# Attention scores made twice, by query and by key, with the row maxima spread through DRAM

**Profiler page.** How to read it: one execution, slowest core, us unless ns; L and a number is a source line. 1 busy time by engine, 2 the same in 40 slices (tenths; PEclk the granted TensorE clock), 3 DMA queues, 4 the chain that set the end, 5 groups by cost and what they waited for, 6 DMA issues and landing times.

```text
span 447.0 us, 8152 instructions
## 1 busy us (share of the span) xinstructions
PE 362.2 (81%) x2625; PEld 258.3 (58%) x2626; DVE 308.2 (69%) x730; ACT 207.1 (46%) x348; POOL 197.6 (44%) x282
## 2 busy tenths in 40 slices
PE   3579799898998998998988868999329999999500
PEld 2456476676765766766756544566318777778300
DVE  2278978989979789899798727996104445445357
ACT  2057757668568577685696713111004333333100
POOL 3324334333533342435232201377734666666643
PEclk9889999999999999999999979999859999999855
DMA  7040011404104104042075422422233444443097
GB/s 219 0 126 2 6 44 42 125 1 118 48 0 117 47 26 140 0 139 76 1 223 178 133 79 92 156 83 105 101 125 107 127 141 126 131 118 121 1 302 262
DMA packets 46394, 44.58 MB, mean 100 GB/s; under 512 B 5147, under 2 KB 44318, under 8 KB 46369
## 3 DMA queue, kind: packets, MB, share of 16 engines
q1 hardware_dynamic: 42528, 35.85, 26.4%
q0 software_dynamic: 3840, 8.40, 5.2%
HBM read 25.36 MB, written 20.97 MB: 104 GB/s over the span
## 4 chain that ended last, share of the span: by engine, by line
PE 35%; DVE 21%; POOL 19%; issue 17%; ACT 3%; DMA 2%; SPq 1%; POOLq 1%; DVEq 0%; ACTq 0%
PE ps L1188 10%; POOL y_dram L451 9%; POOL sorted_rows L443 8%; PE ps L1203 7%; DVE neg_max L989 7%; DVE scores L996 6%; PE ps L1238 5%; PE ps L1263 4%; PE ps L1218 4%; PE ps L1208 3%; POOL pool_carrier L450 2%; ACT scores L1108 2%; DVE w_gu L619 1%; DVE x L629 1%; DMA w_gu<-y_dram 1%
## 5 line engine op out<-in xcount | busy, mean ns | idle before, releaser
L926 POOL TENSOR_TENSOR scores<-scores,neg_max 128x768 f32<-128x768 f32 x32 | 46.9, 1466 | 135.3 <-DVE neg_max L989 135.3
L1122 ACT ACTIVATE attn<-ps 128x512 f32<-128x512 f32 x128 | 73.2, 594 | 57.9 <-PE ps L1188 57.9
L1188 PE MATMUL ps<-ident,scores 128*128 128x128 f32 x512 | 74.8, 279 | 8.1 <-DVE scores L996 4.0
L989 DVE TENSOR_REDUCE neg_max<-scores 128x8 f32<-128x2048 f32 x32 | 73.0, 2280 | 9.3 <-ACT scores L1108 8.6
L1188 PEld LDWEIGHTS ps<-ident,scores 128*128 128x128 f32 x512 | 57.2, 142 | 29.5 <-issue 13.4
L996 DVE TENSOR_SCALAR scores<-scores,neg_max 128x256 f32<-128x256 f32 x128 | 67.8, 590 | 0.4
L1108 ACT ACTIVATE scores<-ps 128x2048 f32<-128x2048 f32 x32 | 60.1, 1879 | 14.6 <-PE ps L1238 14.0
L451 POOL DMA_INDIRECT y_dram<-x_bo,scatter_at x48 | 47.7, 994 | 19.7 <-issue 19.7
L588 DVE TENSOR_TENSOR xn_t<-ps,xn_t 128x128 f32<-128x128 f32 x48 | 14.0, 292 | 59.2 <-ACT xn_t L680 59.2
L765 PE MATMUL ps<-w_gu,xn_t 128*128 x192 | 51.8, 393 | 0.0
L1263 PE MATMUL ps<-attn,v_one 128*32 128x256 f32 x512 | 40.9, 391 | 7.5 <-DVE logits L1047 3.7
(11 more groups left out here) (129 smaller groups left out, 557.1 us busy)
## 6 DMA issues: line engine op xcount, KB each, us to landing
sorted_rows<-zero_rows SPq DMA_DIRECT2D x6, 1024.0 KB, 6.4
x_in<-sorted_rows SPq DMA_DIRECT2D x48, 128.0 KB, 2.2
w_gu<-y_dram SPq DMA_DIRECT2D x16, 256.0 KB, 5.6
x_in<-in_x SPq DMA_DIRECT2D x8, 256.0 KB, 2.7
ctx_t<-in_ctx_t SPq DMA_DIRECT2D x8, 256.0 KB, 3.1
h_rows<-h SPq DMA_DIRECT2D x8, 256.0 KB, 2.3
w_gu<-in_gate SPq DMA_DIRECT2D x4, 512.0 KB, 4.4
w_gu<-in_up SPq DMA_DIRECT2D x4, 512.0 KB, 5.5
```

What stands on the lines that cost most here:

```text
L926: nc.gpsimd.tensor_tensor(rest, rest, neg_max[:, par, mine].unsqueeze(2).to_broadcast([P, 4 * ST - MAX_DVE - MAX_ACT, S]), ALU.add).then_i ...
L989: nc.vector.tensor_reduce(neg_max[:, par, :], scores[:, par].rearrange("p j t k -> p (j t) k"), AX.X, ALU.max, negate=True).then_inc(max_d ...
L1122: nc.scalar.activation(probs[:, s].rearrange("p j q -> p (j q)"), ps_probs[s % 2], ACT.Exp, scale=SCALE).then_inc(probs_done, 1)
L1188: last = nc.tensor.transpose(dst[:, i * P:i * P + P], src, ident[:, :])
```

**Starting point.**

| what | value |
|---|---|
| time, median of 3 runs (range) | 448.95 us (446.62 to 452.03) |
| time of the profiled execution | 448.77 us |
| span of the profiled execution | 447.0 us |
| TensorE matmul busy | 362.2 us, 81% |
| VectorE busy | 308.2 us, 69% |
| ScalarE busy | 207.1 us, 46% |
| GpSimd busy | 197.6 us, 44% |
| granted TensorE clock, mean | 0.938 of full speed |
| DMA traffic | 44.58 MB, mean 100 GB/s |

**Task.**

```python
x = x + xattn(layernorm(x), ctx, ctx)
x = x + moe(layernorm(x))

# xattn
Qf = fft(Q, axis=-1); Kf = fft(K, axis=-1)
scores = abs(einsum('bhsd,bhtd->bhst', Qf, Kf)) / sqrt(HEAD_DIM)
w = softmax(scores, axis=-1)
out = einsum('bhst,bhtd->bhsd', w, V)

# moe: 16 experts, the best 2 for each token, and a shared expert
topk_scores, topk_idx = top_k(flat @ router_w.T + router_bias, 2)
```

**Modification.** The scores of a batch are now made twice. One batch ahead, by query: VectorE reads them in PSUM and takes the maximum of their absolute values (8 times for each batch, 128x1024). The maxima of two units are turned by VectorE in blocks of 32x32, written to DRAM, and read back to all 128 partitions, 1 MB for each half batch. In the batch itself they are made by key: ScalarE takes the absolute value from PSUM to SBUF (8 times, 128x1024), VectorE (5 of 8) or GpSimd (3 of 8) adds the negated maximum, and ScalarE takes the exponential in SBUF, which is what the product with the values reads. The transposes of the scores are gone. Three pairs of PSUM banks serve both kinds of scores in turn.

Further: the loops over batches are unrolled; the inputs stay in x1, so x1 is no longer copied; the normalised rows stay in SBUF instead of being stored to DRAM and loaded again; the bias of the values is folded into the output bias; the additions of the query and key biases and the evacuations of p_x, f_heads and f_h are on ScalarE; and the first block of the shared expert comes after the last batch is done rather than between its steps.

The core of the diff:

```diff
-    (["p_q", "p_k"], ["f_slots0", "f_slots1"], []),
-    (["f_heads"], ["f_out"], []),
-    (["p_v"], [], []),
-    (["f_h"], ["f_router"], ["p_x"]),
...
+    [("p_x", 2), ("p_k0", 2)],
+    [("o3", -1), ("p_k1", 2)],
+    [("p_q0", 2), ("f_slots0", -1), ("f_slots1", -1)],
+    [("o0", 0), ("p_q1", 2)],
+    [("f_heads", -1), ("f_h", -2), ("p_v0", 1)],
+    [("o1", 0), ("f_out0", -1)],
+    [("f_out1", -1), ("p_v1", 1)],
+    [("o2", 0), ("f_router", -2)],
 ]
...
+DVE_USES = ("f_slots0", "f_slots1", "f_out0", "f_out1", "f_router", "bias", "p_v0", "p_v1", "o0", "o1", "o2", "o3")
+LESS_MAX_POOL = (1, 3, 5)
+PROLOGUE = [("p_k0", 0), ("p_k1", 0), ("p_x", 0), ("p_q0", 0), ("p_q1", 0)]
...
+SLOTS = [(kind, at, i) for b in range(-1, B) for i in range(PAIR_SLOTS) for kind, at in (("t", b), ("s", b + 1)) if 0 <= at < B]
...
-        ps_scores = ps[:, 0:4, :]
+        ps_slot = [ps[:, 2 * i:2 * i + 2, :] for i in range(SCORE_SLOTS)]
...
+            def spread_max(b, g):
+                n = 2 * b + g
+                sp.wait_ge(max_t_done, n + 1)
+                for blk in range(4):
+                    sp.dma_start(max_dram[b % 2, g, :, 32 * blk:32 * blk + 32],
+                                 neg_max_t[32 * blk:32 * blk + H, g, :]).then_inc(max_out, 16)
+                if b > 0:
+                    for where, done in enumerate(less_max_done):
+                        sp.wait_ge(done, less_max_number(b - 1, 4 * g + 3, where))
+                sp.wait_ge(max_out, 64 * (n + 1))
+                sp.dma_start(all_max[:, g].rearrange("p m n -> p (m n)"),
+                             max_dram[b % 2, g].rearrange("c q -> (c q)").unsqueeze(0).to_broadcast([P, H * P])).then_inc(max_in[g], 16)
...
+            spread_max(0, 0)
+            load_x(3)
+            spread_max(0, 1)
...
+                spread_max(b, 0)
...
+                elif b < 6:
+                    load_experts((b - 2) * 4, 4)
+                spread_max(b, 1)
+                if b >= 5:
                     clear_rows(b - 5)
...
-            def subtract_max(n, par):
-                mine = slice(MAX_DVE + MAX_ACT, 4 * ST)
-                rest = scores[:, par].rearrange("p j t k -> p (j t) k")[:, mine, :]
-                pool.wait_ge(max_done, n + 1)
-                nc.gpsimd.tensor_tensor(rest, rest, neg_max[:, par, mine].unsqueeze(2).to_broadcast([P, 4 * ST - MAX_DVE - MAX_ACT, S]),
...
+            def less_max(b, i):
+                u, kt = i // 2, i % 2
+                pool.wait_ge(max_in[u // 2], 16 * (b + 1))
+                pool.wait_ge(abs_done, b * PAIR_SLOTS + i + 1)
+                nc.gpsimd.tensor_tensor(z[:, u % 2, kt, :], z[:, u % 2, kt, :], all_max[:, u // 2, u % 2, :],
+                                        ALU.add).then_inc(less_max_done[1], 1)
...
+            def take_max(b, i):
+                u, t = i // 2, i % 2
+                g, hp = u // 2, 1 - u % 2
+                dve.wait_ge(s_full, b * PAIR_SLOTS + i + 1)
+                if i % 4 == 0 and b > 0:
+                    dve.wait_ge(max_t_done, 2 * b - 1 + g)
+                src = ps_slot[SLOT_AT["s", b, i] % SCORE_SLOTS]
+                nc.vector.tensor_reduce(neg_max[:, g, 8 * hp:8 * hp + 8].rearrange("p (j t) -> p j t", t=ST)[:, :, t],
+                                        src.rearrange("p r (m k) -> p (r m) k", m=2), AX.X, ALU.max,
+                                        apply_absolute_value=True, negate=True).then_inc(max_done, 1)
+            def turn_max(b, g):
+                dve.wait_ge(max_done, b * PAIR_SLOTS + 4 * g + 4)
+                if b > 0:
+                    dve.wait_ge(max_out, 64 * (2 * b + g - 1))
+                nc.vector.transpose(neg_max_t[:, g, :], neg_max[:, g, :]).then_inc(max_t_done, 1)
...
-            def take_max(n, par):
-                dve.wait_ge(scores_abs, n + 1)
-                nc.vector.tensor_reduce(neg_max[:, par, :], scores[:, par].rearrange("p j t k -> p (j t) k"),
-                                        AX.X, ALU.max, negate=True).then_inc(max_done, 1)
-            def subtract_max(n, par):
-                dve.wait_ge(max_done, n + 1)
-                for i in range(MAX_DVE):
-                    last = nc.vector.tensor_scalar(scores[:, par, i // ST, i % ST, :], scores[:, par, i // ST, i % ST, :],
-                                                   neg_max[:, par, i:i + 1], None, ALU.add)
-                last.then_inc(less_max[0], 1)
...
-            def take_exp(n, s):
-                act.wait_ge(probs_full, n * 4 + (s + 1))
-                nc.scalar.activation(probs[:, s].rearrange("p j q -> p (j q)"), ps_probs[s % 2], ACT.Exp,
-                                     scale=SCALE).then_inc(probs_done, 1)
...
+            def take_abs(b, i):
+                u, kt = i // 2, i % 2
+                act.wait_ge(t_full, b * PAIR_SLOTS + i + 1)
+                if kt == 0 and b * NU + u >= 2:
+                    made(act, f"o{(u - 2) % NU}", b if u >= 2 else b - 1)
+                nc.scalar.activation(z[:, u % 2, kt, :], ps_slot[SLOT_AT["t", b, i] % SCORE_SLOTS].rearrange("p r n -> p (r n)"),
+                                     ACT.Abs).then_inc(abs_done, 1)
+            def take_exp(b, i):
+                u, kt = i // 2, i % 2
+                where = int(i in LESS_MAX_POOL)
+                act.wait_ge(less_max_done[where], less_max_number(b, i, where))
+                nc.scalar.activation(z[:, u % 2, kt, :], z[:, u % 2, kt, :], ACT.Exp, scale=SCALE).then_inc(probs_done, 1)
...
-            def keep_x1(b, par):
+                    last = nc.scalar.activation(xn[:, b % 2, t, :], x1[:, b * ST + t, :], ACT.Identity, scale=ln_rstd[:, 0, t:t + 1],
+                                                bias=ln_shift[:, 0, t:t + 1])
...
+            def evacuate(name, b):
+                m, n = shared(name, b)
+                src = ps_misc[m]
+                act.wait_ge(misc_full[m], n + 1)
+                if name == "p_x":
+                        made(act, "p_q1", b - 1)
+                    nc.scalar.activation(xn_t[:, :, :].rearrange("p k s -> p (k s)"), src, ACT.Copy).then_inc(misc_read[m], 1)
+                elif name in ("p_k0", "p_k1"):
+                    g = int(name[-1])
+                    nc.scalar.activation(k_t[:, g, :], src[:, 0:S], ACT.Identity, bias=bk[:, g:g + 1]).then_inc(misc_read[m], 1)
+                elif name in ("p_q0", "p_q1"):
+                    g = int(name[-1])
+                    nc.scalar.activation(q_t[:, b % QK, g, :], src[:, 0:S], ACT.Identity, bias=bq[:, g:g + 1]).then_inc(misc_read[m], 1)
+                elif name == "f_heads":
+                    nc.scalar.activation(o_t[:, :, :].rearrange("p k s -> p (k s)"), src, ACT.Copy).then_inc(misc_read[m], 1)
+                elif name == "f_h":
+                    nc.scalar.activation(h_t[:, :, b * S:b * S + S], src.rearrange("p (k s) -> p k s", k=KT),
+                                         ACT.Copy).then_inc(misc_read[m], 1)
...
+            def slot_free(use):
+                n = SLOT_AT[use] - SCORE_SLOTS
+                if n >= 0:
+                    kind, b, i = SLOTS[n]
+                    pe.wait_ge(abs_done if kind == "t" else max_done, b * PAIR_SLOTS + i + 1)
+            def transposed_scores(b, i, m):
+                u, kt = i // 2, i % 2
+                g, hp = u // 2, u % 2
+                dst = ps_slot[SLOT_AT["t", b, i] % SCORE_SLOTS]
+                for r in range(2):
+                    at = slice(ROWS * (2 * hp + r), ROWS * (2 * hp + r) + ROWS)
+                    last = nc.tensor.matmul(dst[:, r, m * S:m * S + S], k_head[at, b % QK, m, g, kt * P:kt * P + P],
+                                            q_t[at, b % QK, g, :], start=True, stop=True)
+                if m == 1:
+                    last.then_inc(t_full, 1)
+            def scores(b, i):
+                u, t = i // 2, i % 2
+                g, hp = u // 2, 1 - u % 2
+                dst = ps_slot[SLOT_AT["s", b, i] % SCORE_SLOTS]
+                for r in range(2):
+                    at = slice(ROWS * (2 * hp + r), ROWS * (2 * hp + r) + ROWS)
+                    last = nc.tensor.matmul(dst[:, r, :].rearrange("p (m k) -> p m k", m=2), q_t[at, b % QK, g, t * P:t * P + P],
+                                            k_head[at, b % QK, :, g, :], start=True, stop=True)
+                last.then_inc(s_full, 1)
...
+            for b in range(-1, B + 2):
+                for i in range(PAIR_SLOTS):
+                    if i == 0 and b + 1 < B:
+                        queries_keys(b + 1)
+                    if b + 1 < B:
+                        slot_free(("s", b + 1, i))
+                    if 0 <= b < B:
+                        slot_free(("t", b, i))
+                        transposed_scores(b, i, 0)
+                    if b + 1 < B:
+                        scores(b + 1, i)
+                    if 0 <= b < B:
+                        transposed_scores(b, i, 1)
+                    for name, at in misc_at(b, i):
```

(215 more changed lines are left out.)

547 lines of the change are left out of this document (185 added, 362 removed).

**After the run.** Run time went up by 32.7%.

The change makes the kernel a third slower. Median 596.12 us of 4 runs (595.14 to 598.75), before 449.49 us of 4 runs (446.62 to 452.03); ratio 1.327, 95% interval 1.318 to 1.337. The profiled execution has a span of 594.3 us, against 447.0 us.

A forecast was written before the change was run, and what follows sets the result against it. No engine over 24 us a batch, but handing pieces through three shared slots makes 26.2; eight batches, 210 us from 28, end near 238 instead of 258.3. Less 2 us given back, 18 us saved: 431 us, 80% range 417 to 452.

The forecast's parts named there:

- The work of each engine: Attention, per batch: TensorE about 23.4 us, VectorE about 20, ScalarE about 21.5; no engine over 24 us.
- TensorE's sum: Attention, per batch: 28.1 us, less 9.3 for 64 transposes, plus 4.6 for scores made again, about 23.4 us.
- its own terms: VectorE per batch: 25.5 us, less 8.1 subtractions, plus 5.7 for five additions, less 3.9 evacuations moved to ScalarE.
- the 1.15 us taken: VectorE in attention: each addition of 1024 elements about 1.15 us, by the rate of its maximum.
- The period of a batch: Attention: 26.2 us a batch instead of 29.5; eight batches 210 us.
- a small allowance for the handing on of pieces: Attention: three engines pass every 128x1024 piece through three shared slots, so 26.2 us a batch, not 24.
- The rival that was stated: Attention: PSUM-ScalarE-addition-ScalarE loop, 3.8 us a piece, 30 us a batch, 462 us; slower by over 1% had 0.15.
- forecast at 28 us: Attention start: batch 0's maxima need their own pass, eight at 1.15 us plus the DRAM trip; batches start at 28 us.
- the forecast 238: Attention end: the last exponential ends near 238 us instead of 258.3.
- The shared expert's first block: After attention: no longer hidden in the last chain, it gives back about 2 us of the gain.
- The trip through DRAM: Attention: counted only in the extra pass for batch 0's maxima before the 28 us start; no later cost given.

**Why the prediction was wrong.**

The prediction was 431 us, 417 to 452 us, faster with a chance of 0.74. It came out at 596 us.

**The main cause.** Projections, transposes and products with the values take turns in two single PSUM banks. In the changed kernel VectorE empties these banks only after it has taken the maximum of one piece (1.22 us) and, at five of eight positions, added the maximum to another (1.22 us). TensorE, which works in program order, cannot start its next use of such a bank before that, and cannot make the next scores before that use; and VectorE's next maximum needs those scores. With this order alone put right, every other part of the change kept, the kernel took 446.73 us instead of 596.12 us: the order accounts for the whole loss of 147 us. With the late order kept, four single banks instead of two and two pairs for the scores instead of three, it took 477.02 us, and with both edits 426.75 us. With such a late order (maximum and subtraction ahead of the evacuations) put alone into the kernel before, that went from 448.87 to 644.96 us.

**The work of each engine: right for TensorE, low for VectorE.** The prediction reckoned that a batch takes 23.4 us of TensorE and about 20 us of VectorE, and that no engine needs over 24 us. With the order put right the positions follow at (248.6 - 36.8)/63 = 3.36 us, 26.9 us a batch, where 26.2 was forecast. From 60 to 180 us TensorE is busy there for 35.37 us of each 40 and VectorE for 32.80, which makes 23.8 and 22.1 us a batch. So TensorE's sum holds, and VectorE's was 2 us short; its own terms (25.5 - 8.1 + 5.7 - 3.9) give 19.2 and not 20. The maximum from PSUM (1.225 us) and the addition on VectorE (1.23 us) are near the 1.15 us taken.

**The period of a batch: the step that failed.** "No engine needs over 24 us" was turned into 26.2 us a batch by a small allowance for the handing on of pieces. Measured in the changed kernel: the first absolute value starts at 34.2 us and the last exponential ends at 400.6 us, so a batch takes 45.8 us, and eight take 156 us more than forecast. A sum of busy times bounds the period from below only. What set it was a circle of dependences, and the prediction never laid out the order of VectorE's instructions around the shared banks, although the change moves it: in the kernel before, the values' bank is emptied ahead of the maximum.

**The rival that was stated: the right kind, the wrong circle.** It was a loop of PSUM, ScalarE, an addition and ScalarE again, with TensorE waiting behind it for one of the three slots of the scores, 3.8 us a piece and 462 us in all. By the code a slot is free as soon as ScalarE has taken the absolute value, or VectorE the maximum, so the addition is not in that loop. TensorE's waits in the changed kernel are for the single banks (45.4 us in the 140 us from 60 to 200 us), and giving one score slot away for two single banks made the kernel 119 us faster.

**The clock adds to it.** While TensorE was kept busy in the kernel before, 38.06 of 40 us, the granted clock was 1.00, the level of 2.4 GHz; in the changed kernel it is busy for 25.77 of 40 us and the clock is 0.81, a mix of 2.4 and 1.2 GHz. So the scores of a position took 1.10 us in one turn of the circle (clock 1.00 from 204.20 to 205.40 us) and 2.05 us in the next (0.50 from 212.10 to 214.20 us). The same 2373 instructions of TensorE were busy for 418.6 us in the changed kernel and for 362.4 us with the order put right: of the 148 us between the two profiled spans 56 us are longer TensorE instructions and 92 us its idle time. How much of the 56 us lies on the path no run separates. From 60 to 220 us the clock went back to 1.00 when nothing but VectorE's order was changed; there it follows the waits. At the end of the attention it did not. The window from 220 to 260 us, with the order put right and then in the kernel before (width, busy time and instructions of PE, PEld, DVE, ACT, POOL, then granted clock, DMA share, GB/s):

```profile
220.00:260.00 40.00, 37.17 (x193) 22.43 (x192) 14.63 (x29) 20.63 (x25) 10.80 (x10) 0.54 0.41 132
220.00:260.00 40.00, 33.84 (x331) 22.59 (x324) 30.97 (x53) 28.76 (x43) 11.38 (x15) 1.00 0.54 172
```

With the order put right TensorE was busy for 3.17, 2.46, 4.00, 4.00 and 2.70 us of each 4 us from 204 to 224 us; near the end of that the clock fell, and it stayed at 0.50 from 224 to 260 us although TensorE is recorded as busy without a break from 224 to 252 us. An estimate from the first of these rows (37.17 us at a mean of 0.54): at full clock they would be up to some 17 us less. Why it stayed low is open. The Trainium skill, "TensorE: Matmul & The Clock Gate", section "What's actually happening", states that the throttled clock is the default and that activity releases it; the two windows from 60 to 100 us agree with that, the stretch from 224 to 252 us does not, and the measurement decides.

**The smaller terms.** The first absolute value was forecast at 28 us and came at 34.2, and at 36.8 with the order put right. In that kernel the last exponential ends at 252.1 us, 14 us after the forecast 238: 9 us of this are the late start and 5 us the longer batches. Its 446.73 us lie inside the range of 417 to 452 us, but even so it is not faster than the kernel before. The shared expert's first block, now in one piece behind the last batch, was put at 2 us; from the last exponential to the first scatter it is 433.3 - 400.6 = 32.7 us against 285.3 - 258.3 = 27.0 us before, 5.7 us more; the block itself is 9.3 us of that stretch (418.28 to 427.58 us). After the first scatter both kernels need the same, 161.0 and 161.7 us. The trip through DRAM was taken as hidden after its first time, and at the pace of the changed kernel that is right: with its load made twice it took 602.08 us, 6 us more.

**What to carry to other kernels.**

When a few PSUM banks are shared in turn, place the instructions that empty them ahead of the long instructions of the same engine, and write the circle down before the sum: who waits for this bank, what stands behind that in program order, and whether the engine that empties the bank waits for it. Here two long VectorE instructions on the wrong side of a 0.4 us evacuation cost 149 us. The mark in a profile is that every engine is idle for a third of the time or more and each waits for another; then look at what ends TensorE's waits before counting anybody's work. The Trainium skill, "PSUM — Partial Sum Buffer", section "Summary: rules for kernel authors", says "Evacuate promptly", for want of space in PSUM. The two kernels in which nothing but VectorE's order was changed agree and put a number on it: 149 us less with the evacuations first, 196 us more with them late.

**What the runs showed of the hardware that was not expected.**

- The circle of waits was paid for twice here: the scores of a position, the same instructions, took 1.10 us in one turn and 2.05 us in the next, because the clock granted to TensorE was 1.00 in one and 0.50 in the other.
- With the order put right TensorE was recorded as busy for 28 us on end, from 224 to 252 us, at a granted clock of 0.50 all the while. There a busy TensorE was not enough to have the full clock back.
- GpSimd's addition of two 128x1024 float32 tiles took 2.35 us, VectorE's 1.23 us as the median and up to 2.25 us with the order put right. One of 1.78 us there (at 120.87 us) lay under a GpSimd multiplication that began at 121.52 us; that the two get in each other's way is argued from the overlap, no run isolates it.
- More single banks for TensorE's mixed work seem worth more than a third pair for the scores even with the order right: 426.75 us in one run against a median of 446.73 us and a lowest of 435.17 us in ten. From 60 to 220 us, at a clock of 1.00 in both, it is 52 positions against 48; the rest of the 20 us can be the low clock at the end of the attention.
